# Cross attention's exps over four PSUM banks at a time, with another set of schedule tables

**Profile.** The page is one execution under the profiler, slowest core; times in us unless marked ns, Lnnn a source line. Parts: engine busy times, 40 slices in busy tenths (PEclk is TensorE's granted clock), DMA queues, the critical chain, the costliest instruction groups (busy, mean ns, idle before and its releaser), DMA issues. The chain is left out here.

```text
span 622.7 us, 17245 instructions
## 1 busy us (share of the span) xinstructions
PE 583.4 (94%) x6776; PEld 420.7 (68%) x6776; DVE 448.2 (72%) x1504; ACT 408.6 (66%) x553; POOL 317.5 (51%) x199
## 2 busy tenths in 40 slices
PE   8987989899999999999999999999999999799994
PEld 4534655677677867777677767777677767576664
DVE  3646568677787888788877878778877886376456
ACT  2337536795659765886569665976579567965661
POOL 5436504545358445664356544754465536245563
PEclk9895899999999999999999999999999999999998
DMA  5741021000200130002100120003000110000000
GB/s 128 216 136 36 20 65 34 12 21 11 63 20 2 28 90 2 21 3 72 44 21 3 55 61 5 18 2 99 18 20 3 46 44 3 2 19 1 2 18 18
DMA packets 31608, 23.09 MB, mean 37 GB/s; under 512 B 2808, under 2 KB 30216, under 8 KB 31528
## 3 DMA queue, kind: packets, MB, share of 16 engines
q1 hardware_dynamic: 23801, 16.59, 9.1%
q10 hardware_dynamic: 7375, 4.97, 2.7%
q0 software_dynamic: 352, 0.43, 0.5%
HBM read 13.90 MB, written 5.46 MB: 31 GB/s over the span
## 5 line engine op out<-in xcount | busy, mean ns | idle before, releaser
L542 POOL TENSOR_TENSOR gl<-g,gh 128x1024 f16<-128x1024 f32 x96 | 204.0, 2134 | 177.7 <-ACT gh L710 114.9
L721 ACT ACTIVATE g<-ps,b 128x512 f32<-128x512 f32 x256 | 168.4, 688 | 86.4 <-PE ps L1009 85.7
L1378 DVE SCALAR_TENSOR_TENSOR acc<-ps,cw,acc 128x128 f32<-128x128 f32 x448 | 126.0, 343 | 81.4 <-PE ps L1030 59.4
L1028 PE MATMUL ps<-w2h,gh 128*128 128x128 f16 x768 | 133.6, 219 | 2.1 <-DVE acc L1378 1.5
L1030 PE MATMUL ps<-w2h,gl 128*128 128x128 f16 x768 | 133.4, 219 | 0.0
L1029 PE MATMUL ps<-w2l,gh 128*128 128x128 f16 x768 | 133.4, 219 | 0.0
L1007 PE MATMUL ps<-x2h,w1h 128*128 128x512 f16 x256 | 97.6, 381 | 9.9 <-ACT g L721 9.9
L1009 PE MATMUL ps<-x2h,w1l 128*128 128x512 f16 x256 | 97.0, 379 | 0.0
L1008 PE MATMUL ps<-x2l,w1h 128*128 128x512 f16 x256 | 97.0, 379 | 0.0
L1028 PEld LDWEIGHTS ps<-w2h,gh 128*128 128x128 f16 x768 | 75.1, 98 | 16.5 <-issue 5.8
L1029 PEld LDWEIGHTS ps<-w2l,gh 128*128 128x128 f16 x768 | 75.1, 98 | 6.1 <-issue 1.4
(11 more groups left out here) (191 smaller groups left out, 909.2 us busy)
## 6 DMA issues: line engine op xcount, KB each, us to landing
q_rep<-q_parts SPq DMA_DIRECT2D x24, 128.0 KB
x<-in_x SPq DMA_DIRECT2D x8, 256.0 KB, 3.2
q_swap<-q SPq DMA_DIRECT2D x16, 128.0 KB, 2.0
w_stage<-in_L_ffn_w ACTq DMA_DIRECT2D x1, 2048.0 KB, 9.7
q_parts<-qx SPq DMA_DIRECT2D x16, 128.0 KB, 1.9
k_rep<-k_parts SPq DMA_DIRECT2D x24, 77.0 KB
out<-fin SPq DMA_DIRECT2D x7, 256.0 KB, 2.5
g<-in_L_ffn_w ACTq DMA_DIRECT2D x6, 256.0 KB, 3.9
```

What stands on the lines that cost most here:

```text
L542: pool.tensor_tensor(gl[:, j % SPLIT_RING, :, :], g32[:, e % RING, :, :], gh[:, j % SPLIT_RING, :, :], ALU.subtract).then_inc(s["lo"], 1)
L721: act.activation(g32[:, e % RING, h, :], bH[:, h, :], ACT.Gelu, bias=b1[:, e, h:h + 1], scale=1.0 / WS).then_inc(s["gelu"], 1)
L1028: pe.matmul(o, ghb, w2h[:, j, h, :], start=(h == 0), stop=False)
L1378: m = dve.scalar_tensor_tensor(out=(acc_all if e == E - 1 else acc)[:, b, :], in0=second_bank(f, e)[:, b * P:(b + 1) * P], scalar=cw[:, b, ...
```

**Timings so far.**

| what | value |
|---|---|
| median of 3 runs | 624.26 us (621.88 to 624.42) |
| the profiled execution | 624.46 us, span 622.7 us |
| PE (matmul) busy | 583.4 us, 94% |
| ACT busy | 408.6 us, 66% |
| DVE busy | 448.2 us, 72% |
| exps (L684) | 64 of 77x1024, 61.9 us, mean 1019 ns |
| gelus (L721) | 256 of 128x512, 168.4 us, mean 688 ns |
| casts on ScalarE (L710) | 64 of 128x1024, 66.8 us, mean 1044 ns |
| matmuls on zeros (L767) | 139, 37.1 us |
| granted PE clock, mean | 0.978 |

**Computes.**

```python
x = layernorm(x + linear_attention(x))                # gelu(q), gelu(k), rotation, normalised by q . mean(k)
# cross attention with 16 heads of 8 channels
scores = einsum('bhqd,bhkd->bhqk', Q, K) / sqrt(8)    # 128 x 77 for each of 32 sequences and 16 heads
attn = softmax(scores)
x = layernorm(x + (attn @ V) @ Wo + bo)
# 16 experts, the best 4 of each token weighted; 128 -> 256 -> 128
acc = sum over e of (gelu(x @ w1[e] + b1[e]) @ w2[e] + b2[e]) * c[:, e]
x = layernorm(x + acc)
```

**Change tried.** The scores of a sequence are computed into all four banks and counted once, and one activation takes their 77x2048 exps; semaphore counts of `t_p` and `prob` halve accordingly. The order of the matmuls goes from two banks at a time to all four in turn. A one-column exp ahead of the first real one (`warm_exp`) is dropped. All tables of places, the counts of matmuls on zeros, and the places at which the weights are prepared are replaced by another set.

```diff
--- before.py
+++ after.py
@@ -83,58 +83,57 @@
 
 
 
-PE_AT = dict(x_t=2, q=4, kv01=5, kv23=14, k_mean=22, kv=32, den=34, out=36, cx_t=43, v1=44, x1_t=60, k=50,
-             q_x=63, scores=(5, 10, 10, 13, 14, 18, 20, 21), max_t=26, scores_t=(30, 35, 38, 40), values=(38,
-             40, 41, 43), wo=54, x2_t=62, logits=0, c_t=57, b2=62, first=3, next=0, second=0, u_t=(43, 48),
-             ao_t=51)
-ACT_AT = dict(x_t=0, q=6, kv23=17, cx_t=42, x1_t=60, k=51, q_x=63, max_t=25, scores_t=(31, 38, 39, 40), x2_t=61,
-              weights=0, c_t=58, gelu=1, high=3, u=(40, 42), ao_t=51)
-DVE_AT = dict(high=3, q=24, kv01=6, kv23=16, k_rot=25, k_mean=22, kv=30, den=33, out=36, norm1=37, norm2=42,
-              x1=51, v1=45, k=52, q_x=63, scores=(5, 9, 9, 13, 15, 20, 20, 22), max=23, pairs=(44, 46), wo=53,
-              x2=58, x2_t=61, logits=0, weights=2, cw=10, b2=61, combine=0, finish=50, q_sin=25, sums=32, xl=0,
-              cw_hl=41)
-POOL_AT = dict(x_beta=35, k_rot=24, q_rot=27, res=30, norm1=38, norm2=38, x1=15, x2=54, finish=30, low=2)
-
-PE_FIRST = dict(x_t=0, q=0, kv01=0, cx_t=8, kv23=1, v1=26, k=40, k_mean=16, kv=27, den=38, out=39, x1_t=48,
-                q_x=55)
-PE_EARLY = dict(scores=(2, 2, 2, 2, 2, 4, 4, 6), max_t=10, scores_t=(16, 18, 22, 35), values=(19, 26, 36, 36),
-                u_t=(36, 50), ao_t=52, wo=57, x2_t=63)
-PE_ONE = dict(x_t=0, q=0, kv01=0, kv23=10, k_mean=12, kv=18, den=18, out=22, cx_t=42, v1=44, k=51, x1_t=49,
+PE_AT = dict(x_t=3, q=7, kv01=8, kv23=22, k_mean=28, kv=32, den=35, out=36, cx_t=43, v1=46, x1_t=54, k=54,
+             q_x=63, scores=(8, 8, 10, 12, 13, 14, 20, 20), max_t=26, scores_t=(29, 35, 39, 40), values=(39, 40,
+             42, 42), wo=55, x2_t=62, logits=0, c_t=57, b2=62, first=3, next=0, second=0, u_t=(43, 45), ao_t=49)
+ACT_AT = dict(x_t=3, q=5, kv23=25, cx_t=42, x1_t=54, k=55, q_x=63, max_t=27, scores_t=(32, 38, 39, 40), x2_t=62,
+              weights=0, c_t=61, gelu=1, high=3, u=(40, 45), ao_t=52)
+DVE_AT = dict(high=3, q=23, kv01=17, kv23=22, k_rot=26, k_mean=26, kv=31, den=33, out=33, norm1=37, norm2=41,
+              x1=49, v1=47, k=57, q_x=63, scores=(5, 8, 9, 11, 15, 16, 20, 20), max=22, pairs=(42, 47), wo=55,
+              x2=59, x2_t=61, logits=0, weights=3, cw=11, b2=61, combine=0, finish=51, q_sin=31, sums=31, xl=1,
+              cw_hl=42)
+POOL_AT = dict(x_beta=31, k_rot=22, q_rot=23, res=34, norm1=39, norm2=41, x1=21, x2=57, finish=27, low=2)
+
+PE_FIRST = dict(x_t=0, q=14, kv01=21, cx_t=26, kv23=40, v1=46, k=52, k_mean=51, kv=52, den=56, out=58, x1_t=58,
+                q_x=63)
+PE_EARLY = dict(scores=(0, 0, 4, 5, 5, 5, 5, 5), max_t=7, scores_t=(9, 14, 21, 30), values=(17, 30, 32, 36),
+                u_t=(39, 47), ao_t=51, wo=54, x2_t=63)
+PE_ONE = dict(x_t=0, q=0, kv01=0, kv23=1, k_mean=6, kv=12, den=18, out=23, cx_t=35, v1=51, k=53, x1_t=63,
               q_x=63)
-PE_ZERO = dict(x_t=0, q=4, kv01=11, kv23=17, k_mean=19, kv=25, den=29, out=30, cx_t=39, v1=54, x1_t=57, k=56,
-               q_x=63, scores=(3, 3, 7, 10, 11, 14, 18, 18), max_t=20, scores_t=(25, 29, 31, 37), values=(32,
-               34, 38, 39), wo=54, x2_t=61, logits=1, c_t=47, b2=56, first=2, next=0, second=2, u_t=(39, 46),
-               ao_t=51)
-ACT_FIRST = dict(x_t=0, q=0, cx_t=7, kv23=3, k=20, x1_t=59, q_x=63)
-ACT_EARLY = dict(max_t=17, scores_t=(25, 27, 29, 33), u=(31, 37), ao_t=49, x2_t=63)
-ACT_ONE = dict(x_t=0, q=7, kv23=13, cx_t=36, k=46, x1_t=45, q_x=52)
-ACT_ZERO = dict(x_t=0, q=8, kv23=20, cx_t=48, x1_t=59, k=57, q_x=63, max_t=23, scores_t=(29, 30, 35, 38),
-                x2_t=62, weights=5, c_t=48, gelu=3, high=3, u=(36, 46), ao_t=52)
-DVE_FIRST = dict(q=0, kv01=4, kv23=5, v1=17, k_rot=8, k_mean=17, q_sin=11, k=36, kv=17, den=18, out=19,
-                 norm1=43, norm2=44, x1=58, q_x=62, xl=0)
-DVE_EARLY = dict(scores=(2, 2, 2, 2, 2, 2, 2, 2), max=4, pairs=(51, 54), wo=56, x2=63, x2_t=63)
-DVE_ONE = dict(q=6, kv01=0, kv23=3, k_rot=13, k_mean=15, q_sin=22, kv=18, den=29, out=36, norm1=37, v1=43,
-               norm2=40, k=55, x1=41, q_x=62, xl=0)
-DVE_ZERO = dict(high=3, q=10, kv01=12, kv23=16, k_rot=18, k_mean=24, kv=24, den=28, out=29, norm1=31, norm2=36,
-                x1=50, v1=50, k=57, q_x=63, scores=(2, 4, 4, 7, 13, 13, 16, 16), max=17, pairs=(39, 44), wo=52,
-                x2=54, x2_t=61, logits=2, weights=4, cw=9, b2=58, combine=1, finish=58, q_sin=18, sums=13, xl=0,
-                cw_hl=26)
-POOL_FIRST = dict(x_beta=22, k_rot=9, q_rot=10, res=16, norm1=24, norm2=25)
-POOL_EARLY = dict(x1=14, x2=63)
-POOL_ONE = dict(x_beta=29, k_rot=7, q_rot=26, res=34, norm1=35, norm2=60)
-POOL_ZERO = dict(x_beta=16, k_rot=21, q_rot=22, res=23, norm1=30, norm2=49, x1=40, x2=57, finish=4, low=2)
+PE_ZERO = dict(x_t=0, q=1, kv01=6, kv23=9, k_mean=26, kv=29, den=30, out=31, cx_t=39, v1=44, x1_t=51, k=56,
+               q_x=63, scores=(4, 5, 6, 8, 13, 13, 19, 20), max_t=23, scores_t=(27, 29, 34, 36), values=(33, 35,
+               38, 39), wo=50, x2_t=63, logits=0, c_t=48, b2=52, first=2, next=0, second=2, u_t=(40, 45),
+               ao_t=47)
+ACT_FIRST = dict(x_t=0, q=15, cx_t=24, kv23=22, k=32, x1_t=63, q_x=63)
+ACT_EARLY = dict(max_t=12, scores_t=(16, 16, 20, 39), u=(32, 40), ao_t=46, x2_t=63)
+ACT_ONE = dict(x_t=0, q=0, kv23=8, cx_t=43, k=53, x1_t=55, q_x=62)
+ACT_ZERO = dict(x_t=0, q=0, kv23=15, cx_t=41, x1_t=55, k=57, q_x=63, max_t=25, scores_t=(27, 29, 35, 37),
+                x2_t=63, weights=1, c_t=51, gelu=3, high=3, u=(37, 41), ao_t=47)
+DVE_FIRST = dict(q=4, kv01=0, kv23=5, v1=31, k_rot=8, k_mean=33, q_sin=11, k=53, kv=41, den=43, out=44,
+                 norm1=57, norm2=57, x1=60, q_x=61, xl=0)
+DVE_EARLY = dict(scores=(0, 0, 0, 0, 0, 0, 0, 9), max=12, pairs=(26, 27), wo=55, x2=61, x2_t=63)
+DVE_ONE = dict(q=0, kv01=0, kv23=6, k_rot=14, k_mean=14, q_sin=16, kv=16, den=20, out=24, norm1=24, v1=34,
+               norm2=26, k=38, x1=35, q_x=62, xl=0)
+DVE_ZERO = dict(high=3, q=2, kv01=8, kv23=16, k_rot=25, k_mean=24, kv=27, den=29, out=29, norm1=31, norm2=38,
+                x1=46, v1=45, k=56, q_x=63, scores=(4, 5, 10, 11, 11, 16, 18, 18), max=20, pairs=(43, 44),
+                wo=53, x2=59, x2_t=62, logits=2, weights=3, cw=11, b2=58, combine=1, finish=45, q_sin=13,
+                sums=35, xl=0, cw_hl=23)
+POOL_FIRST = dict(x_beta=49, k_rot=0, q_rot=2, res=41, norm1=54, norm2=55)
+POOL_EARLY = dict(x1=8, x2=53)
+POOL_ONE = dict(x_beta=37, k_rot=29, q_rot=36, res=36, norm1=40, norm2=51)
+POOL_ZERO = dict(x_beta=20, k_rot=21, q_rot=23, res=23, norm1=23, norm2=34, x1=0, x2=57, finish=16, low=2)
 
 FILL_START = 17
-PE_FILL0 = dict(q=9, kv01=8, kv23=7, k_mean=3, kv=0, den=0, out=0, v1=7, k=0, x1_t=49, q_x=0)
-PE_FILL1 = dict(q=13, kv01=0, kv23=0, scores=0, max_t=4, scores_t=5, kv=3, den=3, out=3, k_mean=0, values=34,
-                wo=3, q_x=7, x2_t=10, v1=5, x1_t=0, u_t=20)
-
-HIGH_W = (50, 59, 73, 74, 75, 76, 86)
-LOW_W = (25, 31, 47, 65, 67, 78, 95)
-SCALE_W = (118,)
-LOAD_W = (27, 44, 49, 69)
-W1_W = (5,)
-ROWS_W = (36, 24)
+PE_FILL0 = dict(q=2, kv01=12, kv23=5, k_mean=1, kv=1, den=2, out=0, v1=6, k=0, x1_t=42, q_x=3)
+PE_FILL1 = dict(q=19, kv01=4, kv23=4, scores=0, max_t=0, scores_t=20, kv=2, den=0, out=0, k_mean=7, values=25,
+                wo=2, q_x=1, x2_t=6, v1=3, x1_t=1, u_t=31)
+
+HIGH_W = (44, 56, 67, 68, 68, 76, 122)
+LOW_W = (76, 78, 80, 80, 92, 96, 124)
+SCALE_W = (119,)
+LOAD_W = (8, 29, 45, 57)
+W1_W = (6,)
+ROWS_W = (17, 59)
 
...
@@ -158,7 +157,6 @@
         idle = sb("idle", [P, T], F16)
         mean_col = sb("mean_col", [P, 1])
         half_pow = sb("half_pow", [P, B])
-        warm_exp = sb("warm_exp", [P, 1])
         w_in = sb("w_in", [P, 3, P])
         wqh = sb("wqh", [P, P], F16)
         wql = sb("wql", [P, P], F16)
@@ -351,7 +349,7 @@
 
             def zero(a):
 
-                since(sp, "t_p", 2 * B * a)
+                since(sp, "t_p", B * a)
                 for row_at in MAX_ROWS:
                     sp.dma_start(q_rep[row_at::32, :, :], zero_rows[:, :, :]).then_inc(s["ld_rep"], 16)
 
@@ -674,15 +672,12 @@
                 for b in range(B):
                     n = B * g + b
                     if p == at["scores_t"][b]:
-                        if n == 0:
-                            act.activation(warm_exp[:, :], xbq[:, :], ACT.Exp)
+                        since(act, "t_p", n + 1)
+
                         since(act, "av_p", n - 1)
                         act.wait_ge(s["i_wl"], 4)
-                        for half in range(2):
-                            two = slice(2 * half, 2 * half + 2)
-                            since(act, "t_p", 2 * n + half + 1)
-                            act.activation(prob[:, b % 2, :].rearrange("p (r n) -> p r n", r=4)[:, two, :], ps[0:CTX, two, :],
-                                           ACT.Exp, scale=float(HD) ** -0.5).then_inc(s["prob"], 1)
+                        act.activation(prob[:, b % 2, :].rearrange("p (r n) -> p r n", r=4), ps[0:CTX, 0:4, :],
```

(20 more changed lines are left out.)

**Forecast.** TensorE was taken to bound the kernel once the first feed-forward group starts. The terms: 624.3 - 2 + 3 + 1 + 1, less 1 for a less crowded opening, about 626 us, range 617 to 633.

**Effect.** Faster: a run takes 1.1% less time than it did.

The changed kernel takes 618.65 us (median of 4 runs, 615.87 to 619.45), the kernel before 624.34 us beside it. The ratio is 0.9885, with a 95% interval of 0.9851 to 0.992: faster by 1.15%, where 626 us was forecast.

The account below looks back on a forecast made before the run.

Parts of the forecast that it names:

- TensorE bounds the middle: Middle: matmuls busy 68.36 of 70 us, work unchanged, so only waits can move: 9.1 us for gelus, 3.7 for exps.
- The new places were priced at nothing in the middle: Middle: the new places pull three exps apart or together by one place, priced at nothing.
- The table load now stands behind the first scores: Ahead of the feed-forward: without the warming exp that hid part of it, the 1.28 us load costs about +1 us.
- The whole exp takes 1.72 us where the pair takes 1.93: ScalarE: 0.2 us saved for each of 32 sequences, some returning through shorter gelu waits: about -2 us.
- The next scores wait 0.8 us longer for a whole exp: Next sequence's transposed scores cannot start at half the exp; eight to twelve times, less what is hidden: about +3 us.
- Four exps of the opening without overlap: Ahead of the feed-forward, one latency chain: four exps add 0.3 us each, +1 us.
- The opening moves by microseconds either way: Opening: tables move fillers and the second group's steps, some microseconds in either direction; clock only 0.78 there.
- The strongest way to the other side: Opening and gelus: redrawn places cut fillers and half the 9.1 us wait, about 618 us; faster overall given 0.27.

**Why the prediction was wrong.**

It forecast 626 us, slower or the same; 618.65 us was measured, 1.15% faster. The causes first. Where a "group" is given in us, it is the fourth of the eight groups of four sequences: 68.37 us before, 66.42 with the change.

**The main cause is the new places of the middle groups.** With the four middle tables alone and all else as before, the kernel took 619.02 us (ratio 0.9896, the whole change 0.9885), and a group fell from 68.37 to 67.13 us. Of those 1.23 us TensorE has 0.70 less busy time for the same 831 matmuls and 0.53 less idle time. TensorE also changes less often between kinds of matmul, with 42 stretches of one kind in a group where there were 52. Moving only the first scores' places made six runs of their seven and took 0.23 us of busy time; the middle tables make five, so this is about 0.47 us of the 0.70, by estimate. Where the rest comes from is open.

**The second cause is the order in which the exp's waits are stated.** Stating the wait for the scores first, with nothing else changed, took 620.72 us (ratio 0.9937). It moves the 1.28 us load of ScalarE's exp table ahead of that wait: ScalarE's idle time before these loads falls from 5.1 to 0.3 us in the span, a group from 68.37 to 67.84 us. In a group the two causes add up (1.23 and 0.53 of the 1.95 us), and computing the exps whole instead of in halves gives 0.13 more. In the time of the whole kernel they do not add up (5.3 and 3.6 of 5.7 us), and the likely reason, not shown, is the opening: its granted clock differed between executions (from 40 to 60 us of the span 0.71 before and 0.82 with the order alone, where these two kernels issue the same work).

**Without the second, the whole change would have lost.** The changed kernel with only the old order of waits took 626.6 us, 0.5% slower than before. A group gained even so (67.00 us); the first experts started at 95.9 us instead of 89.1. The change drops the warming exp, so the first exp came 1.82 us after its scores' start instead of 0.48, and the granted clock was 0.83 and 0.76 in the next two stretches of 20 us instead of 0.91 in both. That the one brought on the other is inferred. 626.6 us is near the number forecast, but it is not the kernel that was built.

Point by point:

- *TensorE bounds the middle; its work stays as it is, so the middle can move only by what TensorE waits.* The bound is right, the second half is wrong: of the 7.2 us that four middle groups gave, 3.9 were busy time. The same matmuls had 66.71 us of busy time in a group before, 66.01 with the new middle places.
- *The new places were priced at nothing in the middle.* This is the step that failed most. The forecast looked only at three places of exps that moved by one; the tables move dozens of other steps, the first scores among them. They give 1.23 us per group.
- *The table load now stands behind the first scores, about +1 us in the opening.* The opposite of what happened: the load ended before the exp's wait for the scores. The diff had moved the wait up by two lines, and the forecast overlooked that. It also overlooked the kernel before, where the load stood behind the scores in the middle groups and ScalarE idled 0.54 us for it.
- *The whole exp takes 1.72 us where the pair takes 1.93.* It takes 1.874 us, so it saves 0.06 us and not 0.2. The estimate took the cost of an element from a 512-wide gelu and a 1024-wide cast, 0.7 ns. From one exp of 1024 (1019 ns) to one of 2048 (1874 ns) it is 0.835 ns. The Trainium skill, page "ScalarE: Activation LUTs", section "What ACT_TABLE_LOAD costs", gives 186 ns and 0.833 ns per element for an activation without pointer operands, which makes 1.89 us as an estimate, and about 93 ns of overlap between neighbours. By that rule the trace agrees within 0.02 us, and joining two exps saves next to nothing.
- *The next scores wait 0.8 us longer for a whole exp, about +3 us.* The direction was right, the sum too large, and what it buys was left out. With the new order of waits and the old places, TensorE's waits for exps from 130 to 570 us rose from 1.3 us with halves (0.8 us at most) to 2.9 us with whole exps (1.6 at most). But the transposed scores, in one piece and over four banks in turn, kept TensorE busy for 1.69 us in a group instead of 2.16. In sum the group was 0.13 us shorter.
- *Four exps of the opening without overlap, 0.3 us each.* No reason was given for it, and the traces do not show it: from the start of the second sequence's scores to the end of its exps it took 2.44 us before (65.46 to 67.90) and 2.34 us with the change (67.11 to 69.45).
- *The opening moves by microseconds either way.* Right, and nothing was gained by it in sum: 1.9 us less to the first experts, 6.3 more in group 0, 4.7 less in group 1.
- *The strongest way to the other side was said to be places that suit the gelus and the opening better, with fewer fillers, at 618 us.* That is the time that came, and half of its reason: gelu waits did fall from 9.1 to 4.5 us (6.6 with the middle tables alone, 6.3 with the order of the waits alone). The fillers, matmuls on zeros, did not become fewer (139 before, 143 after), and changes of kind and the order of the waits were not in it. The number was partly luck.

**What to carry to other kernels.**

When an engine with table loads waits for several things, state the wait that comes last first, or look in the trace whether its load stands before or behind that wait: 5 us of idle time was listed there, on a line of its own. When an engine is busy for 97% of a stretch, do not call that share a floor before you have counted how often the kind of its work changes and where a run of one kind is cut: one run of score matmuls less took 0.23 us from a group. Measure a part of a change in a stretch whose clock is steady, since the whole time also moves with the opening. And read a diff for lines that moved, not only for lines that changed.
